# Graph and expert kernel: four groups of 800 destination columns, one product per edge column, lane one-hots on GpSimd, loads beside other stages

## The chip, the cores and the metric

The kernel runs on one core of a Trainium2 chip. The metric is device time in microseconds (us), the median of three runs. TensorE is called PE, VectorE DVE, ScalarE ACT, GpSimd POOL and SyncE SP.

## The reference

3125 nodes with 256 features and 50000 edges (`src`, `dst`; `dst` is sorted and crowds towards low numbers, since it is drawn as 3125 u²) go through four blocks, each added to x:

```python
edge_index = jnp.stack([src, dst])
x = x + _L0_gnn_ref(_layernorm(x), W0, b0, W1, b1, W2, b2, src, dst)   # three graph convolutions
x = x + _L0_ffn_ref(_layernorm(x)[None], ...)[0]                      # 16 experts, top 2
x = x + _L1_gnn_ref(_layernorm(x), W, Wl, Wr, b, edge_index)          # graph attention, 4 heads
x = x + _L1_ffn_ref(_layernorm(x)[None], ...)[0]                      # 8 experts, top 2
```

A graph convolution is `segment_sum((h * norm_src @ W)[src], dst) * norm_dst + b`. The attention gathers the row of `dst` for every edge, weights it with an exponential, and sums by `src`.

## The kernel before, in words

The kernel is a sequence of stages. Each is a block in which every engine has its own instruction list, ordered by semaphores; a stage begins when all engines have left the one before. SBUF holds x, and one large tensor `big` that the stages share.

**setup** (lines 202 to 247): SP loads `src` and `dst` (L208, L209), then x (L210, L213), then issues the `jobs`: convolution weights, bias rows and small expert tensors (L1376 to L1385, L2055). Only then does it wait for `src` and `dst`. POOL makes constants.

**place_edges** (L541 to L665) sorts edges. A bucket is one window of 128 sources and one group of destinations: 25 windows by 3 groups of 1152 make 75 buckets. Buckets are filled up to whole edge columns of 128 edges, EC = 480 columns in all. DVE makes one hot row per bucket (L602), PE sums them (L688), PE ranks each bucket (L703) and DVE picks the ranks (L636, 75 times). Then comes the place loop: for each of 400 source columns, PE carries 125 edges to their lane (partition) and column by a product of a lane one-hot (128 wide) and a column one-hot (EC wide). DVE makes the lane one-hots for 8 columns at once (L650) and each column one-hot, scaled with the destination (L654); ACT scales the lane one-hots with the source (L680); PE does two products per column, L713 and L715. DVE decodes both sums (L658 to L665).

**count_edges** (L750 to L833) makes the matrix of edge counts. For each of 480 edge columns, PE multiplies a one-hot of the source lane (`rows`) by a one-hot of the destination (`numbers`, 1152 wide), in three products of 384 (L798), into one of two PSUM regions of three banks. DVE makes `rows` for 8 columns (L773) and `numbers` one by one (L776). At the end of a bucket ACT copies the region out (L821), takes the row sum (L822) and clears the region (L825), and SP stores it to `counts` (L833). POOL reads the bucket of every column and grants it when its region has been cleared (L805 to L809).

**degrees**, **convolutions** (L916 to L1186) follow; the latter loads `counts` in blocks of 384 destination columns, 5 windows at a time, beside PE's products (L1047).

**mixture** (experts, twice): `prefetch` (L1394) is a stage in which ACT issues the loads of the expert weights into `big` (L1369) and nothing else runs; then moments (L1223), norm_dense (SP stores `xn_table`, L1263, five tiles in flight), choose, sort_whole, experts, combine. In the sort, DVE makes lane one-hots (L451) and column one-hots (L454), and POOL multiplies the lane one-hots (L467).

**gat_sum** (L1792 to L1956) is the attention: per edge column POOL issues one indirect gather of 128 rows (L1855), PE and DVE do the rest. **gat_finish** (L1963 to L2002) has POOL subtract 1 from x (L1978) while DVE works (L1994, L1995).

Of the kernel before, what the change touches and what calls it, by code (L numbers as in the profile page):

```python
# [30 lines left out]
P = 128  # L31
# [14 lines left out]
REGION = 3 * 512  # L46
# [8 lines left out]
GW = HD + 2 * HEADS  # L55
assert EP * EM == EDGES and TILES % RING == 0 and EM % RING == 0 and PM % RING == 0
# [42 lines left out]
def run(eng, turns, per, body):  # L99

    with eng.Fori(0, turns - 1) as i:
        for r in range(per):
            body(i, r, 2 * per)
    for r in range(per):
        body(turns - 1, r, per - r)
# [18 lines left out]
def allocate(nc, ctx):  # L126
# [17 lines left out]
    k.block_at = sb("block_at", [P, BLOCKS])  # L144
    k.place = sb("place", [P, TILES, 3], F16)
    k.zero_h = sb("zero_h", [P, BLOCK + 4], F16)
# [51 lines left out]
def setup(k, x, src, dst, edge_src, edge_dst, jobs):  # L198
# [3 lines left out]
    with ctx:  # L202
        loaded, made, cleared = sem("loaded"), sem("made"), sem("cleared")
        block = ctx.enter_context(nc.Block())

        @block.sync
        def _(sp):
            sp.dma_start(edge_src, src.rearrange("(p m) -> p m", p=EP)).then_inc(loaded, 16)  # L208
            sp.dma_start(edge_dst, dst.rearrange("(p m) -> p m", p=EP)).then_inc(loaded, 16)  # L209
            sp.dma_start(k.x[:, 0:TILES - 1, :],  # L210
                         x[0:(TILES - 1) * P, :].rearrange("(t p) d -> p t d", p=P)).then_inc(k.x_loaded, 16)
            sp.wait_ge(cleared, 1)
            sp.dma_start(k.x[0:LAST, TILES - 1, :], x[(TILES - 1) * P:NODES, :]).then_inc(k.x_loaded, 16)  # L213
            for job in jobs:
                job(sp)
            sp.wait_ge(loaded, 32)

        @block.vector
        def _(dve):
            dve.memset(k.x[:, TILES - 1, :], 0.0).then_inc(cleared, 1)  # L220
# [8 lines left out]
        def _(pool):  # L229
# [15 lines left out]
            link(pool.iota(k.block_at[:], pattern=[[P * TILES, BLOCKS]], base=0, channel_multiplier=0, **loose))  # L245
# [169 lines left out]
def sort_whole(k, s, batch):  # L415
# [8 lines left out]
    with ctx:  # L424
# [12 lines left out]
        block = ctx.enter_context(nc.Block())  # L437

# [63 lines left out]
class Slots:  # L502
# [6 lines left out]
    def __init__(self, k, ctx):  # L509
# [5 lines left out]
        self.row = sb("row", [P, EC], F16)  # L515
        self.owner = sb("owner", [1, EC], I32)
        self.bank = sb("bank", [1, EC], I32)
        self.ends = sb("ends", [1, BUCKETS], I32)
# [11 lines left out]
def place_edges(k, s):  # L530
# [10 lines left out]
    with ctx:  # L541
# [3 lines left out]
        lane_ready, laneb_ready, chunk_ready, used, placed = (  # L545
            sem(n) for n in ("lane_ready", "laneb_ready", "chunk_ready", "used", "placed"))
# [13 lines left out]
        int_a, int_b = edges(I32), edges(I32)  # L560
        win, part_b, dst_f, group, part_a = (edges() for _ in range(5))
# [19 lines left out]
        slot_a, slot_ab = ps[:, 6, 0:EC], ps[:, 7, 0:EC]  # L581
        turns = EM // (2 * batch)
        assert EM % (2 * batch) == 0
# [3 lines left out]
        def _(dve):  # L587
# [7 lines left out]
            link(dve.scalar_tensor_tensor(group, dst_f, float(2 * GROUP), group, ALU.is_ge, ALU.add))  # L595
            link(dve.scalar_tensor_tensor(part_a, group, -float(GROUP), dst_f, ALU.mult, ALU.add))
            link(dve.tensor_scalar(part_a, part_a, 1.0, None, ALU.add))
# [28 lines left out]
            link(dve.tensor_scalar(region[:], s.owner[:], 1, None, ALU.bitwise_and))  # L626
# [16 lines left out]
            link(dve.tensor_copy(lane, int_b))  # L643
            shape = [EP, batch, P]
            number = k.iota_h[0:EP, 0:P].unsqueeze(1).to_broadcast(shape)
# [11 lines left out]
            number, tmp = s.number[:], k.dst_local[:, 0:EC]  # L657
            link(dve.tensor_copy(number, slot_a))  # L658
            link(dve.tensor_scalar(tmp, number, 1.0, None, ALU.max))
            link(dve.reciprocal(tmp, tmp))  # L660
            link(dve.tensor_tensor(s.row[:], slot_ab, tmp, ALU.mult))
            link(dve.tensor_copy(k.dst_local[:, 0:EC], s.row[:]))
# [76 lines left out]
def count_edges(k, s, counts):  # L739
# [9 lines left out]
    with ctx:  # L749
# [54 lines left out]
        def _(pool):  # L804
            with pool.Fori(0, EC // batch) as i:  # L805
                owner = chunk_values(k, pool, s.owner, i * batch, batch, 1, BUCKETS)
                for r in range(batch):
                    pool.wait_ge(evacuated, owner[r])
                    pool.sem_inc(granted, 1)  # L809
# [1291 lines left out]
```

## Time and profile before

| quantity | value |
|---|---|
| median of 3 runs | 3095.73 us (3095.14 to 3096.07) |
| profiled execution | 3096.22 us, its span 3094.5 us, mean granted clock 0.843 |
| PE busy | 2353.1 us (76%) |
| PE weight loads | 1842.4 us (60%) |
| DVE busy | 1738.4 us (56%) |
| ACT busy | 785.0 us (25%) |
| POOL busy | 831.5 us (27%) |

A busy share is an average over stages with different limits; the rows further down are read by stage. The 1.7 us between span and execution lie around the first and last instruction.

### The profile page before, as it was taken

The numbers are of one execution on the slowest core, as the hardware profiler recorded it, in microseconds if no ns is written. First come the engines' busy times: TensorE is split into PE (matmuls) and PEld (weight loads), VectorE is DVE, ScalarE is ACT, GpSimd is POOL, SyncE is SP. The second block draws the span as 40 slices with busy tenths as digits, with TensorE's granted clock in tenths as the row PEclk, the third lists the DMA queues.
The fourth block names the chain that finished last, engine by engine and source line by source line (L and its number), as shares of the span: only waits on it lengthen the run. The fifth ranks groups of instructions, "written<-read, shape, count | busy, mean of one in ns | idle before, by whom it ended". The sixth has DMA issues, their size and how long they took to land. (4 is left out here: it accounts for less than half of the span.)

```text
span 3094.5 us, 55297 instructions
## 1 busy us (share of the span) xinstructions
PE 2353.1 (76%) x14877; PEld 1842.4 (60%) x14878; DVE 1738.4 (56%) x4418; ACT 785.0 (25%) x2194; POOL 831.5 (27%) x845
## 2 busy tenths in 40 slices
PE   3898777757998999994459982487787877048994
PEld 1343444335887887884359961476676665047992
DVE  4999888774332332220653336567777765764334
ACT  0387555522111111000133332211111110133331
POOL 0000000013001001000033235277777773213216
PEclk8799999988999999997579985678888777558995
DMA  3000222223323333335212221011111137312224
GB/s 68 0 0 0 66 74 70 74 74 108 112 92 101 111 117 94 97 98 181 88 42 69 72 66 57 21 30 30 29 29 29 30 27 18 109 43 63 68 61 128
DMA packets 157534, 204.76 MB, mean 66 GB/s; under 512 B 46162, under 2 KB 117380, under 8 KB 157412
## 3 DMA queue, kind: packets, MB, share of 16 engines
q1 hardware_dynamic: 107156, 115.36, 12.1%
q0 software_dynamic: 31632, 62.59, 10.3%
q10 hardware_dynamic: 18624, 25.17, 2.4%
q8 instruction: 79, 1.29, 0.2%
q14 instruction: 43, 0.35, 0.0%
HBM read 139.28 MB, written 63.27 MB: 65 GB/s over the span
## 5 line engine op out<-in xcount | busy, mean ns | idle before, releaser
L1047 PE MATMUL ps<-big 128*128 128x256 bf16 (+1 forms) x5625 | 638.1, 274 | 18.7 <-DMA big<-convs_held 18.7
L1047 PEld LDWEIGHTS ps<-big 128*128 128x128 f16 x5625 | 551.9, 98 | 93.8 <-DMA big<-convs_held 19.5
L1855 POOL DMA_INDIRECT gat_sum_msg<-gat_table,gat_sum_idx x480 | 457.5, 953 | 222.8 <-issue 143.5
L1887 PE MATMUL ps<-big,gat_sum_hot 128*128 128x260 f32 x960 | 311.1, 480 | 112.4 <-DVE big L1943 112.3
L1887 PEld LDWEIGHTS ps<-big,gat_sum_hot 128*128 128x128 f32 x960 | 213.0, 239 | 188.5 <-DVE big L1943 153.4
L798 PE MATMUL ps<-big 128*128 128x384 f16 (+1 forms) x1440 | 262.6, 335 | 72.0 <-POOLq L809 49.1
L798 PEld LDWEIGHTS ps<-big 128*128 128x128 f16 x1440 | 141.3, 98 | 193.7 <-issue 118.4
L1943 DVE TENSOR_TENSOR big<-big,ps 128x260 f32 x480 | 204.0, 425 | 76.5 <-issue 38.7
L1604 PEld LDWEIGHTS ps<-moe_experts_x_t,moe_experts_w 128*128 128x128 f32 x1920 | 229.1, 196 | 4.9 <-issue 1.9
L1604 PE MATMUL ps<-moe_experts_x_t,moe_experts_w 128*128 128x128 f32 x1920 | 229.7, 279 | 1.1 <-DVE moe_experts_x_t L1557 1.1
L1615 PE MATMUL ps<-big,moe_experts_hid_t 128*128 x960 | 217.8, 380 | 3.3 <-ACT moe_experts_hid_t L1540 3.3
L776 DVE TENSOR_SCALAR big<-iota_h,slots_number 128x1152 f16<-128x1152 f16 x480 | 211.3, 516 | 0.0
L1519 POOL DMA_INDIRECT moe_experts_rows<-xn_table,moe_experts_idx x120 | 129.5, 1079 | 285.9 <-ACT moe_experts_idx L1545 248.9
L1540 ACT ACTIVATE moe_experts_hid_t<-ps,moe_b_t 128x128 f32<-128x128 f32 x480 | 136.8, 370 | 274.1 <-PE ps L1604 274.0
L1615 PEld LDWEIGHTS ps<-big,moe_experts_hid_t 128*128 128x128 f32 x960 | 177.7, 190 | 26.4 <-issue 4.7
L985 POOL DMA_INDIRECT big<-counts,alias_count_at x9 | 8.3, 917 | 668.9 <-issue 668.9
L993 POOL DMA_DIRECT2D pieces<-big x75 | 59.6, 959 | 444.9 <-DVE big L1126 426.5
L1561 DVE COPY moe_experts_w<-big 128x1024 f32 x124 | 86.1, 694 | 159.3 <-PE ps L1604 157.0
L1822 ACT COPY big<-ps 128x512 f32<-128x512 f32 x120 | 66.6, 587 | 410.9 <-PE ps L1870 410.7
L1879 PEld LDWEIGHTS ps<-big 128*128 128x128 f32 x960 | 145.5, 235 | 33.5 <-issue 30.6
L1178 DVE SCALAR_TENSOR_TENSOR convs_v<-ps,deg_in,conv_b 128x256 f32<-128x256 f32 x75 | 36.3, 484 | 220.0 <-PE ps L1047 218.4
L715 PE MATMUL ps<-big 125*128 125x480 f16 x400 | 147.6, 369 | 16.0 <-ACT big L680 16.0
(345 smaller groups left out, 3363.2 us busy)
## 6 DMA issues: line engine op xcount, KB each, us to landing
big<-counts SPq DMA_DIRECT2D x120, 480.0 KB, 4.4
counts<-big SPq DMA_DIRECT2D x75, 288.0 KB, 2.3
big<-in_L_ffn_w ACTq DMA_DIRECT2D x8, 2048.0 KB, 18.6
y_table<-moe_experts_y SPq DMA_DIRECT2D x120, 128.0 KB, 2.0
pieces<-big POOLq DMA_DIRECT2D x75, 192.0 KB, 2.6
big<-in_L_ffn_W ACTq DMA_DIRECT2D x4, 2048.0 KB, 17.2
gat_sum_msg<-gat_table,gat_sum_idx POOLq DMA_INDIRECT x480, 2.4
xn_table<-moe_gate_xn SPq DMA_DIRECT2D x50, 128.0 KB, 1.7
```

Of the source, the lines that this page charges most:

```text
L715: last = pe.matmul(slot_ab, lane_b[:, h, r, :], chunks[:, h, r, :], start=False, stop=False, skip_group_check=True)
L776: dve.tensor_scalar(numbers[:, h * batch + r, 0:GROUP], k.iota_h[:, 0:GROUP], s.number[:, bass.ds(i * (2 * batch) + (h * batch + r), 1)], ...
L798: last = pe.matmul(flat[:, bass.ds(here[n % batch] + j * 512, width)], rows[:, n // batch % 2, n % batch, :], numbers[:, n % (2 * batch), ...
L1047: last = pe.matmul(sums[u % 2][:, 0:width], adj[:, jj % 2, w, i * P:(i + 1) * P], part[:, n % 2, q, w, 0:width], start=(w == 0 and q == 0) ...
L1519: pool.indirect_dma_start(out=rows[:, r, :], out_offset=None, in_=xn_table[:, :], in_offset=bass.IndirectOffsetOnAxis(ap=idx[:, r:r + 1], ...
L1540: last = act.activation(hid_t[:, r % 2, f * P:(f + 1) * P], ps[:, 4 + r % 2, f * P:(f + 1) * P], func, bias=moe.b1_t[:, bass.ds(mine[r], 1 ...
L1604: last = pe.matmul(ps[:, 4 + r % 2, f * P:(f + 1) * P], w1[:, r % 2, h * FF + f * P:h * FF + (f + 1) * P], x_t[:, r % 2, h * P:(h + 1) * P ...
L1615: last = pe.matmul(ps[:, 6 + r % 2, 0:D], hid_t[:, r % 2, f * P:(f + 1) * P], w2[:, :, f * D:(f + 1) * D], start=(f == 0), stop=(f == KF - 1))
L1855: pool.indirect_dma_start(out=msg[:, g, c, :], out_offset=None, in_=table[:, :], in_offset=bass.IndirectOffsetOnAxis(ap=idx[:, g, c:c + 1] ...
L1879: last = pe.matmul(left[:, c * HEADS:(c + 1) * HEADS], hot_t[:, g % 2, c, :], rows[:, bass.ds(windows[c], 1), HD + HEADS:GW], start=True, ...
L1887: pe.matmul(sums[c], hot[:, g, c, :], val[:, g % 2, c, :], start=True, stop=True).then_inc(summed, 1)
L1943: dve.tensor_tensor(here, here, sums[c], ALU.add).then_inc(added, 1)
```

## The change

- Groups: 4 of 800 destinations (100 buckets), EC = 496. `counts` becomes one row per source of 3200 numbers; a store writes 800 columns of one window, and the convolutions' loads take 384 columns of a row for each of 5 windows.
- place_edges: POOL makes the lane one-hots one column at a time, times a power of two that holds the source lane. The destination sits in the column one-hot as 1024 + number, so one product per column carries both, and the decoding takes exponent and mantissa apart. ACT has no part in it.
- count_edges: two products of 400 per edge column instead of three of 384; four PSUM regions of two banks; four store buffers; POOL makes `rows` one column at a time, up to three batches ahead, and grants four columns at a time; SP tells ACT that a bucket is full.
- The loads of x and the `jobs` go from setup to SP in place_edges. The stage `prefetch` is gone: SP issues the first expert weights in moments, choose and sort_whole, two, two and four loads, and the second ones, four loads, in gat_sum.
- Loops of one instruction list over a total that isn't a multiple of the turn are written out.

```diff
-GROUPS, GROUP = 3, 1152
+GROUPS, GROUP = 4, 800
+HALF = GROUP // 2
+REGIONS, REGION = 4, 2 * 512
 BUCKETS = TILES * GROUPS
-EC = -(-((EDGES + BUCKETS * P) // P) // 32) * 32
-BLOCK, BLOCKS = GROUP // 3, GROUPS * 3
+EC = -(-((EDGES + BUCKETS * P) // P) // 16) * 16
+BLOCK, BLOCKS = 3 * P, -(-TILES // 3)
+MANTISSA = 1024
...
-def setup(k, x, src, dst, edge_src, edge_dst, jobs):
+def load_nodes(k, eng, x):
...
+def setup(k, src, dst, edge_src, edge_dst):
...
             sp.dma_start(edge_dst, dst.rearrange("(p m) -> p m", p=EP)).then_inc(loaded, 16)
-            sp.dma_start(k.x[:, 0:TILES - 1, :],
-                         x[0:(TILES - 1) * P, :].rearrange("(t p) d -> p t d", p=P)).then_inc(k.x_loaded, 16)
-            sp.wait_ge(cleared, 1)
-            sp.dma_start(k.x[0:LAST, TILES - 1, :], x[(TILES - 1) * P:NODES, :]).then_inc(k.x_loaded, 16)
-            for job in jobs:
-                job(sp)
             sp.wait_ge(loaded, 32)
...
-def place_edges(k, s):
+def place_edges(k, s, jobs):
...
-            link(dve.tensor_scalar(part_b, int_b, 1.0, None, ALU.add))
+            link(dve.tensor_scalar(power, int_b, 63.0, 8388608.0, ALU.add, ALU.mult))
...
+            for g in range(2, GROUPS):
+                link(dve.scalar_tensor_tensor(group, dst_f, float(g * GROUP), group, ALU.is_ge, ALU.add))
...
-            link(dve.tensor_scalar(part_a, part_a, 1.0, None, ALU.add))
+            link(dve.tensor_scalar(part_a, part_a, float(MANTISSA), None, ALU.add))
...
-            with dve.Fori(0, turns) as i:
-                for h in range(2):
-                    cols = bass.ds(i * (2 * batch) + h * batch, batch)
-                    dve.wait_ge(used, i * 2 + (h + 1))
-                    dve.tensor_tensor(lane_hot[:, h], number, lane[:, cols].unsqueeze(2).to_broadcast(shape),
-                                      ALU.is_equal).then_inc(lane_ready, 1)
-                    for r in range(batch):
-                        one = bass.ds(i * (2 * batch) + (h * batch + r), 1)
-                        dve.tensor_scalar(chunks[:, h, r, :], k.iota_h[0:EP, 0:EC], chunk[:, one], part_a[:, one],
-                                          ALU.is_equal, ALU.mult).then_inc(chunk_ready, 1)
+            dve.tensor_copy(lane, int_b).then_inc(located, 1)
+            for n in range(batches):
+                if n >= 2:
+                    dve.wait_ge(used, n - 1)
+                for r in range(batch):
+                    one = slice(n * batch + r, n * batch + r + 1)
+                    dve.tensor_scalar(chunks[:, n % 2, r, :], k.iota_h[0:EP, 0:EC], chunk[:, one], part_a[:, one],
+                                      ALU.is_equal, ALU.mult).then_inc(chunk_ready, 1)
             dve.wait_ge(placed, 1)
...
+            link(dve.tensor_copy(s.number[:], slot))
+            link(dve.tensor_scalar(low, bits, 23, None, ALU.logical_shift_right))
+            link(dve.tensor_scalar(number, low, -float(72), 0.0, ALU.add, ALU.max))
+            link(dve.tensor_scalar(s.row[:], number, -1.0, None, ALU.add))
+            link(dve.tensor_scalar(low, bits, 13, MANTISSA - 1, ALU.logical_shift_right, ALU.bitwise_and))
+            link(dve.tensor_copy(s.number[:], low))
+            link(dve.tensor_tensor(k.dst_slot[:], s.number[:], s.group_at[:], ALU.add))
+
+        @block.gpsimd
+        def _(pool):
+            pool.wait_ge(located, 1)
+            for n in range(EM):
+                if n >= 2 * batch and n % batch == 0:
+                    pool.wait_ge(used, n // batch - 1)
+                pool.tensor_scalar(lane_p[:, n // batch % 2, n % batch, :], k.iota_h[0:EP, 0:P], lane[:, n:n + 1],
+                                   power[:, n:n + 1].bitcast(F32), ALU.is_equal, ALU.mult).then_inc(lane_ready, 1)
 
         @block.sync
         def _(sp):
+            for job in jobs:
+                job(sp)
             sp.wait_ge(col_ready, 1)
...
+            for n in range(EM):
+                h, r = n // batch % 2, n % batch
+                pe.wait_ge(chunk_ready, n + 1)
+                pe.wait_ge(lane_ready, n + 1)
+                last = pe.matmul(slot, lane_p[:, h, r, :], chunks[:, h, r, :], start=False, stop=False, skip_group_check=True)
...
+            for n in range(EC):
+                if n >= 2 * batch and n % batch == 0:
+                    dve.wait_ge(built, n - batch)
+                dve.tensor_scalar(numbers[:, n % (2 * batch), 0:GROUP], k.iota_h[:, 0:GROUP], s.number[:, n:n + 1], None,
+                                  ALU.is_equal).then_inc(number_ready, 1)
+
+        @block.gpsimd
+        def _(pool):
+            def make_rows(b):
+                if b >= ROWS:
+                    pool.wait_ge(built, (b - ROWS + 1) * batch)
+                for r in range(batch):
+                    n = b * batch + r
+                    pool.tensor_scalar(rows[:, b % ROWS, r, :], k.iota_h[:, 0:P], s.row[:, n:n + 1], None,
+                                       ALU.is_equal).then_inc(row_ready, 1)
+
+            def grant(b):
+                for need in chunk_values(k, pool, s.need, 2 * b, 2, 1, BUCKETS):
+                    pool.wait_ge(evacuated, need)
+                    pool.sem_inc(granted, 1)
...
+                pe.wait_ge(row_ready, n + 1)
                 pe.wait_ge(number_ready, n + 2)
-                pe.wait_ge(granted, n + 1)
-                for j in range(3):
...
+                if n % 4 == 0:
+                    pe.wait_ge(granted, n // 4 + 1)
+                for j in range(2):
...
+                act.wait_ge(full, b + 1)
...
+                sp.dma_start(table[:, w, g * GROUP:(g + 1) * GROUP], stage[:, b % STAGES, :]).then_inc(stored[b % STAGES], 16)
...
-                                 table[j, :, c * STEP:(c + 1) * STEP, 0:width]).then_inc(fetched[jj % 2][c], 16)
+                                 table[:, c * STEP:(c + 1) * STEP, j * BLOCK:j * BLOCK + width]).then_inc(fetched[jj % 2][c], 16)
...
+def load_beside(block, jobs):
+
+    @block.sync
+    def _(sp):
+        for job in jobs:
+            job(sp)
...
-    prefetch(k, moe.name + "_weights", loads)
-    moments(k, moe.name + "_ln", k.x)
+    moments(k, moe.name + "_ln", k.x, loads=loads[0:2])
...
+        choose(k, moe, softmax_first, key[:], node[:], valid[:], loads[2:4])
...
+            sort_whole(k, s, 5, loads[4:])
...
-                [lambda eng, w=w: load_experts(k, eng, moe0, w, 0, E0) for w in range(2)])
+                [lambda sp, w=w, g=g: load_experts(k, sp, moe0, w, g, g + 4) for g in range(0, E0, 4) for w in range(2)])
...
+        gat_sum(k, gat_table, gat_rows, acc, k.big[:, E1 * 2048:E1 * 2048 + TILES * D],
+                [lambda sp, w=w: load_experts(k, sp, moe1, w, 0, E1) for w in range(2)])
```

## Rows read from the trace of the kernel before

**Rows 1.** Windows: stage bounds, length, busy us (instructions) per engine, PE clock, DMA.
```profile
core 0: us, PE busy (x) PEld busy (x) DVE busy (x) ACT busy (x) POOL busy (x), PEclk, DMA share, GB/s
117.60:302.40 184.80, 168.32 (x802) 78.40 (x802) 181.80 (x450) 152.40 (x425) 0.00 (x0) 0.99 0.00 0
309.90:649.30 339.40, 264.72 (x1446) 142.00 (x1446) 279.14 (x541) 170.89 (x225) 0.00 (x0) 0.96 0.21 66
1430.40:1469.80 39.40, 0.00 (x0) 0.00 (x0) 0.00 (x0) 0.00 (x0) 0.00 (x0) 0.54 0.98 337
1988.00:2632.90 644.90, 511.51 (x2400) 419.02 (x2400) 448.35 (x1200) 84.52 (x241) 457.51 (x480) 0.79 0.24 28
```

**Rows 2.** Timeline, setup's end: start us, us, engine, line, operation, count, idle before.
```profile
5.21 0.18 POOL L247 IOTA place<- 128x25 f16 x1
...
27.16 3.07 SPq L1385 DMA_DIRECT2D moe_b_sb<-in_L_ffn_b  x1
30.84 0.37 DVE L589 TENSOR_SCALAR big<-big 125x400 int32<-125x400 int32 x1 [29.16 <-PEq L202]
```

**Rows 3.** Timeline of DVE, the bucket rows and the picks of ranks.
```profile
37.11 13.09 DVE L602 TENSOR_SCALAR big<-big 125x400 f16<-125x400 f16 x75
...
66.98 1.09 DVE L636 COPY_PREDICATED big<-big,ps 125x400 f32<-125x400 uint16 x2 [0.20 <-PE ps L703]
68.27 1.09 DVE L636 COPY_PREDICATED big<-big,ps 125x400 f32<-125x400 uint16 x2 [0.20 <-PE ps L703]
```

**Rows 4.** Timeline of DVE, a batch of the place loop and the decoding's reciprocal.
```profile
120.16 1.22 DVE L650 TENSOR_TENSOR big<-iota_h,big 125x1024 f16<-125x1024 f16 x1
121.30 2.60 DVE L654 TENSOR_SCALAR big<-iota_h,big 125x480 f16<-125x480 f16 x8
...
303.60 3.15 DVE L660 RECIPROCAL dst_local<-dst_local 128x480 f32<-128x480 f32 x1
```

**Rows 5.** Timeline of DVE, a batch of the count loop.
```profile
391.19 1.23 DVE L773 TENSOR_TENSOR big<-iota_h,slots_row 128x1024 f16<-128x1024 f16 x1 [1.69 <-PE ps L798]
392.34 3.52 DVE L776 TENSOR_SCALAR big<-iota_h,slots_number 128x1152 f16<-128x1152 f16 x8
395.83 1.22 DVE L773 TENSOR_TENSOR big<-iota_h,slots_row 128x1024 f16<-128x1024 f16 x1
```

**Rows 6.** Groups by line in the count stage: count, busy us, mean ns, idle before.
```profile
L798 PE MATMUL ps<-big 128*128 128x384 f16 (+1 forms) x1440 | 262.6, 335 | 72.0 <-POOLq L809 49.1 <-DVE big L776 10.2 <-issue 6.7
L825 ACT CAST ps<-zero_h 128x1155 f32<-128x1155 f16 x75 | 84.4, 1126 | 6.8 <-ACT row_sums L822 0.4
L821 ACT CAST big<-ps 128x1152 uint16<-128x1152 f32 x75 | 83.7, 1116 | 171.6 <-PE ps L798 171.3
```

**Rows 7.** Timeline of the experts' sort, DVE and POOL side by side.
```profile
1553.67 0.38 DVE L454 TENSOR_SCALAR moe_sort_chunks<-iota_h,moe_chunk 128x64 f16<-128x64 f16 x2
...
1553.67 1.87 DVE L454 TENSOR_SCALAR moe_sort_chunks<-iota_h,moe_chunk 128x64 f16<-128x64 f16 x5
...
1553.95 1.25 POOL L467 TENSOR_TENSOR moe_sort_both<-moe_sort_lane_hot,moe_part_b 128x640 f16<-128x640 f16 x1 [40.61 <-DVE moe_sort_lane_hot L451]
```

**Rows 8.** The line query on the sort's DVE line: duration ns minimum, median, maximum.
```profile
L454 DVE TENSOR_SCALAR moe_sort_chunks<-iota_h,moe_chunk x100: 226/229/1306, 1553.7 to 2790.8; 128x64 f16<-128x64 f16 x50, 128x56 f16<-128x56 f16 x50
```

**Rows 9.** POOL's own operations: two timeline rows of setup, and the line query on L1978.
```profile
1.14 0.29 POOL L233 TENSOR_SCALAR_AFFINE_SELECT ident<-ones 128x128 f32<-128x128 f32 x1
...
L1978 POOL TENSOR_SCALAR x_sb<-x_sb x5: 3471/4215/4383, 2633.2 to 2649.4; 128x1280 f32<-128x1280 f32 x5
```

**Rows 10.** Timeline of DVE in gat_finish, beside and after POOL's five operations.
```profile
2641.83 4.28 DVE L1994 TENSOR_TENSOR big<-big,gat_finish_inv 128x1280 f32<-128x1280 f32 x1
2646.14 4.16 DVE L1995 TENSOR_TENSOR big<-big,gat_finish_b 128x1280 f32<-128x1280 f32 x1
...
2654.53 1.49 DVE L1995 TENSOR_TENSOR big<-big,gat_finish_b 128x1280 f32<-128x1280 f32 x1
```

**Rows 11.** Timeline of the two prefetch stages, ACT's queue.
```profile
1431.72 37.71 ACTq L1369 DMA_DIRECT2D big<-in_L_ffn_w  x8
...
2678.36 14.97 ACTq L1369 DMA_DIRECT2D big<-in_L_ffn_W  x4
```

**Rows 12.** Timeline of POOL in gat_sum: two gathers that follow each other.
```profile
1990.46 0.95 POOL L1855 DMA_INDIRECT gat_sum_msg<-gat_table,gat_sum_idx  x1 [0.30 <-issue]
1991.71 0.95 POOL L1855 DMA_INDIRECT gat_sum_msg<-gat_table,gat_sum_idx  x1 [0.30 <-issue]
```

**Rows 13.** DMA issues on the page: KB each, us from issue to landing.
```profile
big<-counts SPq DMA_DIRECT2D x120, 480.0 KB, 4.4
counts<-big SPq DMA_DIRECT2D x75, 288.0 KB, 2.3
```

More of the change, by code:

```diff
@@ L45 @@
 PIECES = 3
-REGION = 3 * 512
 HW = D + 4
@@ L96, in loop, with run @@
         self.n = start + count * per
-def run(eng, turns, per, body):
-    with eng.Fori(0, turns - 1) as i:
+def run(eng, total, per, body):
+    turns = (total - per) // per
+    with eng.Fori(0, turns) as i:
         for r in range(per):
             body(i, r, 2 * per)
-    for r in range(per):
-        body(turns - 1, r, per - r)
+    for n in range(turns * per, total):
+        body(n // per, n % per, total - n)
 def bank(r):
@@ L412, in owners, with sort_whole @@
     return values
-def sort_whole(k, s, batch):
+def sort_whole(k, s, batch, loads):
     nc = k.nc
@@ new lines, in _ @@
+        @block.gpsimd
[11 more added lines that the diff above has]
+                    pool.sem_inc(granted, 1)
+            make_rows(0)
+            grant(0)
+            for b in range(1, ROWS - 1):
+                make_rows(b)
+            for b in range(batches):
+                if b + 1 < batches:
+                    grant(b + 1)
+                if b + ROWS - 1 < batches:
+                    make_rows(b + ROWS - 1)
@@ L813, in _ @@
             for b in range(BUCKETS):
-                here = ps[:, 3 * ((b + 1) % 2):3 * ((b + 1) % 2) + 3, :]
-                if b < BUCKETS - 1:
-                    act.wait_ge(built, chunk_values(k, act, s.ends, b, 1, 1, EC)[0] + 2 * batch)
-                else:
-                    act.wait_ge(built, EC + 2 * batch)
-                if b >= 2:
-                    act.wait_ge(stored[b % 2], 16 * (b // 2))
-                act.copy(stage[:, b % 2, :].rearrange("p (j d) -> p j d", d=BLOCK), here[:, :, 0:BLOCK]).then_inc(staged, 1)
@@ L822, in _ @@
-                act.copy(s.sums[:, b:b + 1], here[:, 2, BLOCK:BLOCK + 1]).then_inc(copied, 1)
+                first = 2 * ((b + 1) % REGIONS)
+                here, mine = ps[:, first:first + 2, :], stage[:, b % STAGES, :].rearrange("p (j d) -> p j d", d=HALF)
+                act.wait_ge(full, b + 1)
+                if b >= STAGES:
+                    act.wait_ge(stored[b % STAGES], 16 * (b // STAGES))
+                act.copy(mine, here[:, :, 0:HALF]).then_inc(staged, 1)
+                act.copy(s.sums[:, b:b + 1], here[:, 1, HALF:HALF + 1]).then_inc(copied, 1)
@@ L839 @@
+            for b in range(BUCKETS):
+                if b < BUCKETS - 1:
+                    sp.wait_ge(built, chunk_values(k, sp, s.ends, b, 1, 1, EC)[0])
+                else:
+                    sp.wait_ge(built, EC)
+                sp.sem_inc(full, 1)
+                if b:
+                    store(b - 1)
+            store(BUCKETS - 1)
+            for j in range(STAGES):
+                sp.wait_ge(stored[j], 16 * len(range(j, BUCKETS, STAGES)))
 class Alias:
@@ L1200, in _, with moments @@
         pool.wait_ge(added, 1)
-def moments(k, name, src, loaded=None, row=None):
+def moments(k, name, src, loaded=None, row=None, loads=()):
     nc = k.nc
@@ L1388, with choose @@
 SMALL_LOADS = 64
-def prefetch(k, name, jobs):
-    ctx, sem, sb = phase(k, name)
-    with ctx:
-        block = ctx.enter_context(k.nc.Block())
-        @block.scalar
-        def _(act):
-            for job in jobs:
-                job(act)
-def choose(k, moe, softmax_first, key, node, valid):
+def load_beside(block, jobs):
[3 more added lines that the diff above has]
+            job(sp)
+def choose(k, moe, softmax_first, key, node, valid, loads):
     nc = k.nc
@@ L1417, in choose @@
         wide = [P, TILES, e]
+        load_beside(block, loads)
         @block.gpsimd
@@ L1780, in _, with gat_sum @@
                 dve.tensor_copy(w_all[:, half, HD:HD + 8], ps[:, 2, half * 8:half * 8 + 8]).then_inc(done, 1)
-def gat_sum(k, table, rows, acc, room):
+def gat_sum(k, table, rows, acc, room, loads):
     nc, ps = k.nc, k.ps
@@ L2082, in build @@
         mixture(k, moe1, xn_table, y_table, ACT.Gelu, True, k.x[:], False,
-                [lambda eng, w=w: load_experts(k, eng, moe1, w, 0, E1) for w in range(2)], out)
+                [], out)
 def kernel(**inputs):
```

208 lines of the change are left out of this document (77 added, 131 removed).

## The prediction

> **What bounds the kernel now.** No engine is busy throughout, so I read stage by stage: first the windows [rows 1], then the timeline around each edit. The place loop lasts 184.8 us and DVE is busy for 181.8 of them: DVE sets it. A batch of 8 source columns is one L650 of 1.22 us and eight L654 [rows 4]. The count stage lasts 339.4 us with DVE busy 279.1 and PE 264.7 [rows 1]: DVE's batch takes 395.83 − 391.19 = 4.64 us [rows 5], and 60 such batches make 278; the other 61 us are friction at bucket ends, where PE waits 49.1 us for POOL's grant [rows 6]. Before the place stage DVE stands idle for 29.16 us, until SP has issued its last small load [rows 2]. Two prefetch stages have no engine at work: ACT's queue issues loads for 37.71 and 14.97 us [rows 11]. In gat_sum POOL's gathers follow each other every 1.25 us [rows 12]; 480 of them are 602 of the stage's 644.9 us [rows 1].
>
> **The change, part by part**, in us against the profiled execution (3096.2, of which the span is 3094.5; the median of the runs is 0.5 lower).
>
> *Setup.* SP waits for `src` and `dst` alone. They are issued by 1.6; POOL's constants end at 5.4 [rows 2]; nothing shows when the two landed, and the nearest row is 4.4 us from issue to landing for 480 KB [rows 13]. I let the place stage begin at 7.0 instead of 30.84: **−23.8** (bounds −20 and −25). The moved loads, 28 us of SP's queue, then run beside the place stage; SP must have issued them before it copies the two extra rows to `hot`. That copy is ready some 30 us into the stage, so they just fit; if they don't, up to 5 us is lost there.
>
> *More buckets.* 25 more L602 at 13.09/75 = 0.175 [rows 3] and one more comparison of 0.6: **+5.0**. 25 more L636: two pairs start 1.29 apart, 0.645 each [rows 3]: **+16.1**.
>
> *The decoding* loses the reciprocal of 3.15 [rows 4] and is otherwise of the same length: **−3.3**.
>
> *The place loop.* L650 leaves DVE, ACT leaves altogether, PE's products halve. What is left on DVE is one L654 per column, (2.60 − 0.50)/7 = 0.30 apart [rows 4]. New is a POOL TENSOR_SCALAR of 128 elements per column. What does it cost, and can it run beside DVE's?
>
> The price: POOL's shortest operations in this trace need about 0.16 before the elements count (0.18 for 25 elements, [rows 2]). On that, an affine_select of 128 takes 0.29 (1.0 ns per element) and TENSOR_SCALAR on 1280 float32 at least 3.47 (2.6 ns per element) [rows 9]; the half-precision product of 640 in the sort takes 1.25 (1.7 ns per element) [rows 7]. For 128 elements that is 0.29, 0.49 and 0.38. I take 0.38, since that row has the operand type and is between the ends, and keep the ends.
>
> Beside DVE: in the sort, L454 takes 0.229 in the median but up to 1.306 [rows 8], and the long one is the one under which POOL's 1.25 runs. Two free L454 start 0.38 − 0.23 = 0.15 apart, so five would take 0.83, yet five take 1.87 [rows 7]: a POOL operation of 1.25 cost DVE 1.04. In gat_finish DVE's operation takes 1.49 alone and 4.16 to 4.28 beside POOL's of 4.2 [rows 10, 9]. So the two engines exclude each other, save for an overlap: 1.25 − 1.04, some 0.2, in the sort; and 3.47 + 1.49 − 4.2 = 0.76 in gat_finish, half of DVE's operation, which here would be 0.15. I take 0.19. A column then costs 0.30 + 0.38 − 0.19 = 0.49, and 400 cost 198: **+13**. PE's one product and ACT are far below that.
>
> *The count loop.* L773 leaves DVE. L776 is spaced (3.52 − 0.52)/7 = 0.43 for 1152 elements [rows 5] and L454 0.15 for 64 [rows 7], 0.26 ns per element, so 0.34 for 800. With POOL: 0.34 + 0.38 − 0.19 = 0.53 per column, 262 for 496 columns. ACT's share of a bucket, two copies of 1.12 [rows 6] and the row sum, becomes about 0.83 + 0.17 + 0.83 = 1.8, so 184 in all: hidden. Friction, 61 with two regions, should fall to some 15 with four. 277 against 339.4: **−62**. Queued behind POOL's grants are its next `rows`; three batches lie ahead, so a grant that waits is felt by PE only after some 12 us. With POOL at 0.29 or 0.49 per operation the two loops together give −129 or +50 instead of my −49.
>
> *Prefetch.* Both stages go, less the step into the next: −38.2 and −15.4, **−53.6** [rows 11]. Their transfers need cover: at 337 GB/s [rows 1] the two 2 MB loads in moments take 12.4, that stage is 12 long, so `xn_table` stores queued behind them on SP lose at most 5; six more lie beside choose and sort (66 us together). The four loads in gat_sum compete with the first gathers for some 28 us: **+2** (0 to 10).
>
> *gat_sum.* 16 more gathers at 1.25 on the engine that sets the stage [rows 12]: **+20.1**.
>
> *Costed at nothing:* the convolutions' loads in pieces of 768 bytes. The stores before were already of that piece and 288 KB landed in 2.3 [rows 13], which makes 3.8 for 480 KB, against 4.4 now, and PE never waited for them. One heavy-row gather instead of nine is no worse.
>
> Sum: −23.8 + 5.0 + 16.1 − 3.3 + 13 − 62 − 53.6 + 2 + 20.1 = −86.5, so 3009.7: I predict **3010**.
>
> What the Trainium skill says against this change: SBUF — State Buffer, section "Who interferes with whom", calls the pair of ports that DVE and GpSimd share an exclusive lock, under which the second to issue fully blocks for the whole instruction. The trace agrees in kind: 1.306 against 0.229 for the same DVE operation [rows 8]. Taken to the letter it leaves no overlap, which is the first rival. GPSIMD Engine Reference, section 3.1, gives 2.6 cycles per element at 1.2 GHz; an estimate from that page would be 0.44 for 128 elements with the fixed 0.16, and the total 54 higher.
>
> **The rivals.**
>
> 1. *Slower: the whole of both operations adds up.* Place 0.30 + 0.38 = 0.68 and count 0.34 + 0.38 = 0.72 per column; 896 columns cost 0.19 more each, +170, and the total is 3180. The change loses from the point where a column costs 0.10 more than I take (86.5/896), that is, with half of the overlap gone or POOL at 0.48. For it: 4.2 beside 1.49 in gat_finish looks like a sum. Against: the sort's 1.04 for 1.25. 17%.
> 2. *No exclusion for such short operations.* Then POOL's 0.38 alone paces both loops: place 152 (−33), count 188 + 15 (−136), total 2890. For it: each operation is shorter than the spacing, and buffers of 16 columns let them slip past each other. Against: rows 7, 8 and 10. 12%.
> 3. *PE's clock drops.* PE would be busy for 0.33 of 0.53 in the count, after 0.78 of the stage with clock 0.96 now; gat_sum has 0.79 busy at a mean clock of 0.79 [rows 1]. At 1.2 GHz an 801-wide product pair takes 0.67, count stays at about 339, and the total is 3072. The place loop doesn't feel it (0.41 under 0.49). 9%.
>
> **How the numbers follow.** Forecast 3010 with 62%, its own range 2930 to 3100 (POOL at 0.29 gives 2930, at 0.49 gives 3109). The range for 8 in 10 is 2895 to 3125: it leaves out most of rival 1 above (about 11%) and the rest of rival 2 below (about 8%). What a measurement of this kernel can tell from no change is about 0.2%, 6 us. Faster by more: 60 of the 62, all of rivals 2 and nearly all of 3, 80%. Within it 3%, slower 17%.
>
> **What would show it.** The place stage should begin near 7 us. In the place loop, POOL's operations should be near 0.38 and DVE's L654 should show two lengths, a free one and one longer by POOL's; columns should be 0.49 apart and the loop near 198 us. The count stage should last near 277 with hardly any wait for POOL's grants. No empty stages before the experts, experts' first products not waiting for weights, gat_sum near 665. If POOL's operations come at 0.5 or more apart while DVE shows no long ones, POOL's own price was my error; if DVE's are all free and columns are 0.38 apart, the exclusion was. The prediction is wrong above all if the price of one POOL operation is, since each 0.1 us is 90 us.

## The result, and the profile after

The changed kernel takes 3201.07 us (median of 4 runs, 3198.93 to 3202.55) against 3095.9 for the kernel before: a ratio of 1.0338, 95% interval 1.032 to 1.0356. It is slower by 105 us where 86.5 less was forecast. The profiled execution took 3202.02 us, with a span of 3200.3.

The windows of the changed kernel, by stage: constants and first loads, the place stage up to its loop, the place loop, the count stage, gat_sum. Columns as in [rows 1].

```profile
core 0: us, PE busy (x) PEld busy (x) DVE busy (x) ACT busy (x) POOL busy (x), PEclk, DMA share, GB/s
0.00:6.60 6.60, 0.00 (x0) 0.01 (x1) 0.76 (x8) 0.02 (x1) 3.53 (x14) 1.00 0.18 61
6.60:114.60 108.00, 81.97 (x213) 33.39 (x213) 89.61 (x242) 0.00 (x0) 0.00 (x0) 0.64 0.24 46
114.60:429.00 314.40, 227.79 (x399) 41.41 (x399) 165.68 (x401) 0.00 (x0) 314.16 (x400) 0.50 0.00 0
434.50:789.00 354.50, 232.99 (x1000) 110.11 (x1000) 209.61 (x497) 169.97 (x301) 351.24 (x496) 0.85 0.16 59
2087.00:2754.10 667.10, 524.58 (x2480) 429.40 (x2480) 462.88 (x1240) 86.94 (x249) 472.95 (x496) 0.79 0.29 40
```

POOL is busy for 314.16 of 314.40 us in the place loop and for 351.24 of 354.50 in the count stage. DVE, which set the place loop before and most of the count stage ([rows 1]: 181.8 of 184.8 and 279.1 of 339.4), is down to 53% and 59%. The timeline shows the place loop as one unbroken row of POOL, and DVE in bursts of 8 with gaps:

```profile
114.84 314.29 POOL L675 TENSOR_SCALAR big<-iota_h,big 125x128 bf16<-125x128 f16 x400 [109.98 <-DVE big L650]
...
149.79 0.87 DVE L656 TENSOR_SCALAR big<-iota_h,big 125x496 f16<-125x496 f16 x2
153.63 3.32 DVE L656 TENSOR_SCALAR big<-iota_h,big 125x496 f16<-125x496 f16 x8 [2.96 <-PE ps L713]
159.91 0.58 DVE L656 TENSOR_SCALAR big<-iota_h,big 125x496 f16<-125x496 f16 x1 [2.96 <-PE ps L713]
```

That is 314.29/400 = 0.786 us per column; [rows 4] had 3.7 for 8 on DVE. Between 156.95 and 159.91 DVE issues nothing, and POOL's operations follow each other no faster:

```profile
156.80 3.90 POOL L675 TENSOR_SCALAR big<-iota_h,big 125x128 bf16<-125x128 f16 x5
```

Five in 3.90 are 0.78 each, without DVE for most of them. The prediction had named a sign for this: POOL's operations 0.5 or more apart while DVE shows no long ones mean that POOL's own price was the error. The duration of one operation in ns (minimum, median, maximum), DVE's and POOL's:

```profile
L656 DVE TENSOR_SCALAR big<-iota_h,big x400: 398/430/585, 114.6 to 420.3; 125x496 f16<-125x496 f16 x134
L675 POOL TENSOR_SCALAR big<-iota_h,big x400: 783/792/1044, 114.8 to 428.3; 125x128 bf16<-125x128 f16 x134
```

No DVE operation of the loop is longer than 0.585 us, so none waited for a whole POOL operation. In the count stage, by line:

```profile
L777 POOL TENSOR_SCALAR big<-iota_h,slots_row 128x128 f16<-128x128 f16 x496 | 351.2, 727 | 5.4 <-POOLq L546 5.4
L813 PE MATMUL ps<-big 128*128 128x400 f16 x992 | 230.4, 395 | 119.3 <-POOLq L783 88.1 <-DVE big L767 21.2 <-POOL big L777 10.0
L767 DVE TENSOR_SCALAR big<-iota_h,slots_number 128x800 f16<-128x800 f16 x496 | 209.6, 493 | 137.1 <-PE ps L813 136.0 <-PEq L546 0.6
```

POOL's rows take 351.2/496 = 0.71 each. PE's wait for grants rose from 49.1 [rows 6] to 88.1, where the prediction expected hardly any: the grants stand in the queue of an engine that is never free.

The other parts came out as worked out. The moved loads and the place of the first prefetch stage:

```profile
6.60 0.37 DVE L594 TENSOR_SCALAR big<-big 125x400 int32<-125x400 int32 x1 [4.92 <-PEq L212]
...
1569.05 0.43 DVE L1199 TENSOR_TENSOR x_sb<-x_sb,convs_v 128x256 f32<-128x256 f32 x1
1570.87 1.01 SPq L1383 DMA_DIRECT2D big<-in_L_ffn_w  x2
1570.91 1.41 DVE L1237 BATCH_NORM_STATS2 moe_ln_stats<-x_sb 128x6 f32<-128x256 f32 x4 [1.44 <-PEq L197]
```

DVE starts on the edges at 6.60 instead of 30.84 [rows 2], and 1.4 us instead of 39.6 lie between convolutions and the first experts' moments.

| part | forecast | measured |
|---|---|---|
| setup | −23.8 | −24.2 |
| place stage up to its loop | +21.1 | +21.2 (108.0 against 86.8) |
| place loop | +13 | +131 (first L656 to decoding, 315.7 against 184.8) |
| decoding | −3.3 | −3.2 |
| count stage | −62 | +15 (354.2 against 339.2) |
| prefetch stages | −53.6 | −53.5 |
| gat_sum | +22.1 | +22.4 |

The remaining −3 lie mostly in the first experts (516.0 us against 518.0). The two loops miss by 195 us, which is more than the whole miss of 192.

### The profile page after: what moved, and what is told of

It is laid out like the page before. It is cut to its first block and busy times, and to the rows that moved or that the text cites. A ratio compares the mean times of both kernels' runs of the same rounds, so it can differ in the third digit from the quotient of the medians.

```text
span 3200.3 us, 51214 instructions
## 1 busy us (share of the span) xinstructions
PE 2413.2 (75%) x14159; PEld 1791.6 (56%) x14160; DVE 1680.9 (53%) x4415; ACT 634.5 (20%) x1853; POOL 1504.4 (47%) x1747
## 5 line engine op out<-in xcount | busy, mean ns | idle before, releaser
L1060 PEld LDWEIGHTS ps<-big 128*128 128x128 f16 x5625 | 552.3, 98 | 94.6 <-DMA big<-convs_held 19.8
L1865 POOL DMA_INDIRECT gat_sum_msg<-gat_table,gat_sum_idx x496 | 472.9, 954 | 226.7 <-issue 148.7
L1899 PE MATMUL ps<-big,gat_sum_hot 128*128 128x260 f32 x992 | 321.2, 479 | 118.6 <-DVE big L1955 118.4
L675 POOL TENSOR_SCALAR big<-iota_h,big 125x128 bf16<-125x128 f16 x400 | 314.3, 798 | 110.0 <-DVE big L650 110.0
L777 POOL TENSOR_SCALAR big<-iota_h,slots_row 128x128 f16<-128x128 f16 x496 | 351.2, 727 | 5.4 <-POOLq L546 5.4
L813 PE MATMUL ps<-big 128*128 128x400 f16 x992 | 230.4, 395 | 119.3 <-POOLq L783 88.1
L713 PE MATMUL ps<-big 125*128 125x496 f16 x400 | 228.4, 571 | 88.3 <-DVE big L656 46.5
L767 DVE TENSOR_SCALAR big<-iota_h,slots_number 128x800 f16<-128x800 f16 x496 | 209.6, 493 | 137.1 <-PE ps L813 136.0
L813 PEld LDWEIGHTS ps<-big 128*128 128x128 f16 x992 | 109.1, 110 | 240.6 <-issue 189.6
L656 DVE TENSOR_SCALAR big<-iota_h,big 125x496 f16<-125x496 f16 x400 | 165.6, 483 | 140.5 <-PE ps L713 140.5
L713 PEld LDWEIGHTS ps<-big 125*128 125x128 bf16 x400 | 41.5, 104 | 275.2 <-DVE big L656 139.5
```

The source lines that it names most:

```text
L656: dve.tensor_scalar(chunks[:, n % 2, r, :], k.iota_h[0:EP, 0:EC], chunk[:, one], part_a[:, one], ALU.is_equal, ALU.mult).then_inc(chunk_re ...
L675: pool.tensor_scalar(lane_p[:, n // batch % 2, n % batch, :], k.iota_h[0:EP, 0:P], lane[:, n:n + 1], power[:, n:n + 1].bitcast(F32), ALU.i ...
L713: last = pe.matmul(slot, lane_p[:, h, r, :], chunks[:, h, r, :], start=False, stop=False, skip_group_check=True)
L767: dve.tensor_scalar(numbers[:, n % (2 * batch), 0:GROUP], k.iota_h[:, 0:GROUP], s.number[:, n:n + 1], None, ALU.is_equal).then_inc(number_ ...
L777: pool.tensor_scalar(rows[:, b % ROWS, r, :], k.iota_h[:, 0:P], s.row[:, n:n + 1], None, ALU.is_equal).then_inc(row_ready, 1)
L813: last = pe.matmul(flat[:, bass.ds(here[n % batch] + j * 512, width)], rows[:, n // batch % ROWS, n % batch, :], numbers[:, n % (2 * batch ...
```

## The experiments

**Theory A** (formed from the trace of after): a POOL TENSOR_SCALAR of 128 elements costs 0.58 us by itself with one comparison, 0.775 with comparison and multiplication. That alone paces the loops; DVE matters only in the count stage. **Theory B** (my first rival): POOL's price is near 0.38, and the exclusion of DVE and POOL adds DVE's time to it.

**Price.** A stage of its own in the changed kernel, after the convolutions, with a line per form:

```diff
+            for r in range(N):
+                pool.tensor_scalar(dst[:, r, cut], k.iota_h[:, cut], two[:, 0:1], None, ALU.is_equal).then_inc(done, 1)
+            pool.wait_ge(done, N)
+            for r in range(N):
+                pool.tensor_scalar(dst[:, r, cut].bitcast(BF16), k.iota_h[:, cut], two[:, 0:1], two[:, 1:2], ALU.is_equal, ALU.mult).then_inc(done, 1)
...
+            for r in range(2 * N):
+                dve.tensor_scalar(wide[:, r, 0:800], k.iota_h[:, 0:800], two[:, 0:1], None, ALU.is_equal).then_inc(wrote, 1)
```

> A stage of its own stands between the convolutions and the first experts and does nothing for the output; it adds its own length to the time. In it POOL runs 16 operations of each of nine forms with no other engine at work, then the same forms beside DVE. Theory (POOL's own price): the comparison of 128 half-precision elements with one pointer scalar comes at a spacing of 0.58 to 0.60 us, the one with two operations and two pointer scalars into bf16 at 0.77 to 0.79, with DVE silent; beside a DVE TENSOR_SCALAR of 800 half-precision elements the first rises to about 0.9, beside DVE copies out of PSUM it stays at 0.59. Rival (exclusion makes the length): alone, both forms are near 0.38 and only beside DVE do they reach 0.7 to 0.8. The forms with 16 and 512 elements give the fixed part and the slope: the theory of my prediction (0.16 fixed and 1.7 ns per element) gives 0.19 and 1.03; if the fixed part is the large one, 16 elements take over 0.4.

The timeline of POOL, then of DVE. L1402: one comparison, pointer; L1405: with multiplication, into bf16; L1408: comparison with a constant; L1411: float32; L1414: addition; L1417 and L1420: 512 and 16 elements; L1423 and L1427: products; L1430, L1433, L1436: L1402, L1405, L1402 again, with DVE beside them.

```profile
1573.65 9.27 POOL L1402 TENSOR_SCALAR big<-iota_h,big 128x128 f16<-128x128 f16 x16 [205.99 <-DVE big L1376]
1583.03 12.39 POOL L1405 TENSOR_SCALAR big<-iota_h,big 128x128 bf16<-128x128 f16 x16
1595.50 7.91 POOL L1408 TENSOR_SCALAR big<-iota_h 128x128 f16<-128x128 f16 x16
1603.52 9.25 POOL L1411 TENSOR_SCALAR big<-big 128x128 f32<-128x128 f32 x16
1612.86 9.29 POOL L1414 TENSOR_SCALAR big<-iota_h,big 128x128 f16<-128x128 f16 x16
1622.25 24.62 POOL L1417 TENSOR_SCALAR big<-iota_h,big 128x512 f16<-128x512 f16 x16
1646.95 4.67 POOL L1420 TENSOR_SCALAR big<-iota_h,big 128x16 f16<-128x16 f16 x16
1651.71 29.69 POOL L1423 TENSOR_TENSOR big<-iota_h,big 128x1024 f16<-128x1024 f16 x16
1681.48 6.18 POOL L1427 TENSOR_TENSOR big<-iota_h,big 128x128 f16<-128x128 f16 x16
1687.76 13.08 POOL L1430 TENSOR_SCALAR big<-iota_h,big 128x128 f16<-128x128 f16 x16
1700.94 12.87 POOL L1433 TENSOR_SCALAR big<-iota_h,big 128x128 bf16<-128x128 f16 x16
1713.92 9.25 POOL L1436 TENSOR_SCALAR big<-iota_h,big 128x128 f16<-128x128 f16 x16
...
1689.66 11.03 DVE L1379 TENSOR_SCALAR big<-iota_h,big 128x800 f16<-128x800 f16 x27
1700.95 12.66 DVE L1383 TENSOR_SCALAR big<-iota_h,big 128x496 f16<-128x496 f16 x32 [0.26 <-POOL big L1430]
1713.93 15.49 DVE L1388 CAST big<-ps 128x400 f16<-128x400 f32 x32 [0.32 <-POOL big L1433]
1729.45 5.49 DVE L1392 TENSOR_SCALAR big<-iota_h,big 128x800 f16<-128x800 f16 x16
```

(The view of DVE starts at 1690, so 27 of the 32 operations of L1379 are in its first line.) Divided by 16: 0.58 for the comparison, 0.775 with the multiplication, both with DVE silent. Theory B's 0.38 is out. 512 elements take 1.54, 16 take 0.29: 1.25 more for 496 elements is 2.5 ns per element, and 0.25 is fixed. The pointer costs 0.09 of it (0.49 for L1408), and the second operation with its second pointer, into bf16, 0.19; the three weren't taken apart here. Float32 in place of half precision and addition in place of comparison cost nothing (L1411, L1414). Products are cheaper: 0.39 for 128 elements, 1.86 for 1024. Beside DVE's 800-wide operation the comparison takes 13.08/16 = 0.82, 0.24 more; beside DVE copies out of PSUM it stays at 0.58. The form of the place loop rises by 0.03 only (0.80). Two sizes were expected otherwise: about 0.9 beside DVE, and over 0.4 for 16 elements if the fixed part was the large one; 0.82 and 0.29 came.

**No DVE.** In both loops DVE makes only the first 16 one-hots, and PE reuses them:

```diff
+                if n >= 2:
+                    continue
                 for r in range(batch):
...
-                pe.wait_ge(chunk_ready, n + 1)
+                pe.wait_ge(chunk_ready, min(n + 1, 2 * batch))
...
+                if n >= 2 * batch:
+                    continue
                 dve.tensor_scalar(numbers[:, n % (2 * batch), 0:GROUP], k.iota_h[:, 0:GROUP], s.number[:, n:n + 1], None,
```

> DVE makes only the first 16 column one-hots of each of the two loops and PE reuses them; the placing of edges and the counts are then not those of the reference, and destinations are clamped so that the gathers stay inside their table. Everything POOL does is unchanged. Theory (POOL's own price): the place loop stays at 400 x 0.775 = 310 us against 314 in the changed kernel, and the count stage falls from 354 to about 496 x 0.59 + 10 = 300; total about 3140. Rival (exclusion): with DVE gone from the loops POOL runs at 0.38, the place loop takes 155 and the count stage 200; total near 2890.

The kernel took 3137.1 us (one run). Windows of the place loop and of the count stage:

```profile
114.60:425.50 310.90, 227.99 (x399) 41.47 (x399) 6.39 (x17) 0.00 (x0) 310.49 (x400) 0.50 0.00 0
431.00:722.50 291.50, 192.79 (x1000) 96.39 (x1000) 6.58 (x17) 169.89 (x301) 288.93 (x496) 0.99 0.20 71
```

With 6 us of DVE in each, the place loop still takes 311 us (after: 314) and the count stage 291.5. Theory A holds: POOL's own price makes the place loop, and DVE's presence costs POOL 4 us there and 351.2 − 288.9 = 62 in the count stage, 0.126 per column.

**One operation.** In the place loop POOL leaves out the multiplication:

```diff
-                pool.tensor_scalar(lane_p[:, n // batch % 2, n % batch, :], k.iota_h[0:EP, 0:P], lane[:, n:n + 1],
-                                   power[:, n:n + 1].bitcast(F32), ALU.is_equal, ALU.mult).then_inc(lane_ready, 1)
+                pool.tensor_scalar(lane_p[:, n // batch % 2, n % batch, :], k.iota_h[0:EP, 0:P], lane[:, n:n + 1],
+                                   None, ALU.is_equal).then_inc(lane_ready, 1)
```

> In the place loop POOL's operation only compares; the multiplication with the power of two that holds the source lane is left out, so source lanes are lost, and destinations are clamped to stay inside the gathers' table. DVE's and PE's work is as in the changed kernel. Theory (the loop is POOL's own price): it falls from 314 us to 400 x 0.60 = 240, since the comparison alone comes every 0.58 us and the one with multiplication every 0.775. Rival (exclusion with DVE makes the length): DVE's operations are the same, so the loop stays within 10 us of 314.

3134.2 us (one run). The window of the place loop:

```profile
113.40:365.20 251.80, 227.74 (x399) 41.63 (x399) 148.31 (x400) 0.00 (x0) 251.68 (x400) 0.50 0.00 1
```

251.8 against 314.4, with all of DVE's work still there. It is 0.63 per column rather than the 0.60 expected, 0.05 above the comparison's own price; that DVE's work beside it is the cause wasn't tried. POOL still writes bf16 here, so the output type is at most 0.05 of the 0.19 above.

**Lane one-hots back to DVE,** in both loops (both_dve) and in the place loop alone (place_dve). ACT scales with the power:

```diff
+                dve.tensor_tensor(lane_hot[:, n % 2], k.iota_h[0:EP, 0:P].unsqueeze(1).to_broadcast([EP, batch, P]),
+                                  lane[:, n * batch:(n + 1) * batch].unsqueeze(2).to_broadcast([EP, batch, P]),
+                                  ALU.is_equal).then_inc(hot_made, 1)
...
+                act.activation(lane_p[:, n // batch % 2, n % batch, :], lane_hot[:, n // batch % 2, n % batch, :], ACT.Copy,
+                               scale=power[:, n:n + 1].bitcast(F32)).then_inc(lane_ready, 1)
...
+                if n % batch == 0:
+                    dve.tensor_tensor(rows[:, n // batch % ROWS], k.iota_h[:, 0:P].unsqueeze(1).to_broadcast(shape),
+                                      s.row[:, n:n + batch].unsqueeze(2).to_broadcast(shape), ALU.is_equal).then_inc(row_ready, batch)
```

> The changed kernel with the one-hots by lane back where they were: in the place loop DVE makes 8 of them at once and ACT scales them with the power of two; in the count loop DVE makes 8 rows at once and POOL only grants. The four groups, the one product per column, the four regions and the moved loads stay. Both theories: place loop 50 x (1.2 + 8 x 0.305) = 183 us against 314, count stage 62 x (1.2 + 8 x 0.34) + 15 = 258 against 354, total 3201 - 131 - 96 = 2974, faster than both kernels. If the four groups or the one product themselves cost something that POOL hides, the total stays above 3030.

> Only the place loop's one-hots by lane go back to DVE and ACT; POOL still makes the rows of the count loop. Both theories: 3201 - 131 = 3070; the count stage stays at 354.

both_dve: 2956.77 us, ratio to before 0.955 (0.9534 to 0.9566). place_dve: 3065.31, 0.9898 (0.9881 to 0.9914). Windows of both_dve, place loop with decoding and count stage:

```profile
114.60:303.30 188.70, 122.06 (x401) 38.53 (x401) 187.67 (x457) 122.30 (x400) 0.00 (x0) 0.98 0.00 1
303.70:544.50 240.80, 194.14 (x1000) 96.45 (x1000) 238.01 (x559) 167.57 (x300) 0.00 (x0) 0.99 0.24 86
```

So the rest of the change is worth 139 us, and the one-hots on POOL cost 3201.07 − 2956.77 = 244, 136 in the place loop and 109 in the count stage. DVE is busy for 238 of the count stage's 240.8 us: the friction of 61 us is down to 3. The expectation of 2974 was 17 too long, all of it in the count stage (258 expected), mostly the 15 for friction. place_dve, expected at 3070, came within 5.

**Regions.** both_dve with a grant for each column (reg4_each), and with two regions besides (reg2_each):

```diff
-                for need in chunk_values(k, pool, s.need, 2 * b, 2, 1, BUCKETS):
+                for need in chunk_values(k, pool, s.owner, batch * b, batch, 1, BUCKETS):
...
-                if n % 4 == 0:
-                    pe.wait_ge(granted, n // 4 + 1)
+                pe.wait_ge(granted, n + 1)
...
-REGIONS, REGION = 4, 2 * 512
+REGIONS, REGION = 2, 2 * 512
```

> The kernel both_dve with POOL granting each column by its own bucket, as before the change, in place of four at a time; four regions stay. POOL's queue needs some 3.6 us for 8 columns against DVE's 3.9, so the count stage stays at 241 to 250.

> reg4_each with two regions of PSUM instead of four. In the kernel before, two regions went with 61 us of friction over 75 buckets, 0.8 each; with 100 smaller buckets I expect 60 to 90 us, a count stage of 300 to 330. If it stays under 260, the four regions bring nothing and the friction before lay in the larger groups or in ACT reading POOL's and PE's progress itself.

reg4_each: 2957.01 us (one run), count stage 240.8, as in both_dve. reg2_each: 3044.09 (one run), with this window of the count stage and these waits:

```profile
303.50:630.90 327.40, 227.82 (x996) 105.66 (x996) 242.37 (x559) 168.29 (x300) 0.00 (x0) 0.87 0.17 63
...
DVE big L772 <- PE ps L804: 81.9, 46, 4.7
PE ps L804 <- POOLq L782: 80.9, 77, 2.6
```

With the same DVE work, the stage is 87 us longer, and DVE and PE wait for each other and for grants. The four regions remove all of it.

**Sharing.** In `half` POOL makes the rows of every second batch of the count loop; in `third`, on top, the lane one-hots of every third batch of the place loop, with four buffers.

```diff
-                if n % batch == 0:
+                if n % (2 * batch) == 0:
                     dve.tensor_tensor(rows[:, n // batch % ROWS], k.iota_h[:, 0:P].unsqueeze(1).to_broadcast(shape),
...
+                if b % 2 and b + 2 < batches:
+                    make_rows(b + 2)
```

> The kernel both_dve, but in the count loop POOL makes the rows of every second batch, one column at a time, and DVE those of the others. 248 operations of POOL at 0.8 to 0.9 are 200 to 220 us, under the stage's 241, so POOL doesn't pace it; what it costs DVE decides. By the run price, 32 DVE operations beside POOL took 13.0 us, 0.41 each against 0.34 free, so one POOL operation costs DVE 0.13: 248 x 0.13 = 32 us lost, 31 x 1.22 = 38 gained, count stage 235 (230 to 245), time within 0.3% of both_dve. Rival (the lock is held for the whole of POOL's operation): 248 x 0.58 = 144 lost, count stage near 345, time near 3060.

> The kernel half, and in the place loop POOL makes the scaled one-hots by lane of every third batch, DVE and ACT those of the others; four buffers for them instead of two. POOL's 128 operations at about 0.8 us are 102 us of a loop of 183, so they don't pace it if four buffers give the lead. DVE gains 16 x 1.22 = 20 us and loses, by what the run price shows for this pair of forms, little: 32 operations of 496 columns took 12.7 us beside POOL, 0.39 each against 0.305 free, 0.085 per DVE operation while POOL runs, 102/183 of 400 of them, 19 us. So by the measured prices it is a wash: loop 175 to 185 us, time 2945 to 2955. If the slots' own placing in time lets them slip past each other, up to 15 us are gained.

half: 2952.97 us, 0.9536 (0.952 to 0.9551), count stage 236.1. third: 2948.75, 0.9518 (0.9501 to 0.9535), place stage 290.7 against 294.9. Groups of half in the count stage:

```profile
L790 POOL TENSOR_SCALAR big<-iota_h,slots_row 128x128 f16<-128x128 f16 x247 | 231.4, 956 | 0.0
L775 DVE TENSOR_SCALAR big<-iota_h,slots_number 128x800 f16<-128x800 f16 x494 | 200.0, 479 | 0.0
```

DVE's operations cost 200.0/494 = 0.40 here against 172.2/496 = 0.35 in both_dve: of the 38 us that DVE is relieved of, 28 come back because it works beside POOL. The price measured beside DVE forecast this stage to 1 us; the rival that POOL holds DVE off for its whole operation would have given 345.

POOL's share was sized too small, though: 200 to 220 us expected, 231.4 measured, so POOL has no slack either; in `third` its 128 operations take 144.7 us, 1.13 each, where 0.8 was expected. The durations (ns, minimum, median, maximum) in `half` and one stretch of `third` show where that comes from:

```profile
L790 POOL TENSOR_SCALAR big<-iota_h,slots_row x248: 817/828/1883, 301.9 to 534.2; 128x128 f16<-128x128 f16 x124
L773 DVE TENSOR_TENSOR big<-iota_h,slots_row x31: 1204/1206/1248, 301.9 to 527.7; 128x1024 f16<-128x1024 f16 x31
...
150.74 1.86 POOL L697 TENSOR_SCALAR big<-iota_h,big 125x128 bf16<-125x128 f16 x1
150.82 1.21 DVE L657 TENSOR_TENSOR big<-iota_h,big 125x1024 f16<-125x1024 f16 x1
```

A POOL operation that meets DVE's product over 8 one-hots (L773, L657) takes 1.9 us instead of 0.8, while DVE's stays at its 1.21. Beside it POOL loses about 1.05 of the 1.21 us, and that makes up the difference: 248 × 0.81 + 31 × 1.05 = 233 us in `half`. In both loops of the changed kernel DVE has no such operation, so it plays no part there. The 4 us that each of the two steps gains are within what the two comparisons can tell apart; only both steps together (0.9518 against 0.955) come near to it.

## Why the prediction was wrong

- **Setup, more buckets, decoding, prefetch, gat_sum:** right, each to 0.5 us. The costs were counts times spacings of the same operation, or idle stretches, in rows 2, 3, 4, 11 and 12.
- **The price of one POOL operation** is the step that failed: "I take 0.38, since that row has the operand type and is between the ends". The runs show 0.58 in the count stage's form and 0.775 in the place loop's. Type was the wrong likeness: the half-precision row was a product of two tensors, and L1427 shows that this is the cheaper form (0.39). The row of the right instruction, TENSOR_SCALAR in gat_finish [rows 9], had the right slope, 2.6 ns per element against 2.5 measured, and its 0.49 for 128 elements is what a comparison with a constant costs (L1408). The kernel's forms have a pointer, which adds 0.09, and the second operation of the place loop was given no price at all. So the upper end of 0.49 lay below both forms: bounds taken from other forms weren't bounds.
- **The overlap with DVE** (0.19 per column) failed too, in the place loop. At the true price the rule gives 0.30 + 0.775 − 0.19 = 0.885 per column, 354 us; 314 were measured, 0.01 per column above POOL alone. In the count stage it gives 0.34 + 0.58 − 0.19 = 0.73 against 0.71 measured; there DVE adds 0.126 to POOL's time, near the rule's 0.15. A rule that fits one loop and misses the other isn't shown to be right. It came from pairs in which one engine held the other nearly throughout, and the pairs in these two loops don't do that.
- **Rival 1** gave 3180, close to 3201, by a mechanism that the runs refute: columns of 0.68 and 0.72 as sums of two engines' time. The place loop is POOL alone (311 us with DVE idle), so the closeness is luck. Its turning point, POOL at 0.48, was passed by both prices.
- **Rival 3**, the falling clock of PE, is seen but costs nothing here: 0.85 in the count stage from 0.96, and 0.50 in the place loop from 0.99 [rows 1]. PE at that clock needs 0.57 per column of the place loop (228 us for 400) and is hidden behind POOL's 0.79.
- **Friction** of 15 us was too much for four regions: 3 with DVE setting the stage, and 87 more with two.
- **The exclusive lock.** Where the rule of the Trainium skill (SBUF — State Buffer, "Who interferes with whom") says that the second to issue fully blocks for the whole instruction, the runs differ by pair. They agree for a DVE operation with two tensors from SBUF, beside which POOL's operation grows from 0.8 to 1.9 us, though in the stretch shown POOL's record starts 0.08 before DVE's and DVE isn't the one that waits. They don't agree for the pair that the change puts side by side: with 0.58 of POOL alone and two DVE operations of 0.34, the three take 0.82, not 1.26. Beside DVE copies from PSUM POOL stays at 0.58.
- **The rate per element.** The estimate in the prediction from the Trainium skill (GPSIMD Engine Reference, section 3.1), 0.44, was nearer than my 0.38 and still short of 0.58. The section gives its 2.6 cycles, by its 1.2 GHz an estimate of 2.2 ns, for TENSOR_TENSOR; measured are 1.6 ns per element for that and 2.5 for TENSOR_SCALAR.

With POOL at its true prices and all other terms as they stood, the sum would have been 354 − 184.8 = +169 for the place loop and 496 × 0.73 + 15 − 339.4 = +38 for the count stage, in all +170 instead of −86.5. The measured +106 lies 64 below that: 38 from the overlap in the place loop, 23 from overlap and friction in the count stage, 3 from the rest. So the missed price alone turns the sign, and part of it was made good by an error the other way.

## What to carry to other kernels

Price an operation that moves to another engine from rows of the same instruction form, fixed part and pointer scalars included, and give each further ALU operation its own price. Where the trace has none and the operation runs hundreds of times, that price is the forecast, and the range must reach well past rows of other forms. One operation on 8 one-hots at once on DVE (1.2 us, 0.15 each) beats single ones on POOL (0.58 to 0.78) even when DVE is the engine that sets the stage. Where both share such work, look for DVE operations on two tensors: in `half` POOL lost about 1 us to each of them.

## What the runs showed of the hardware

- A POOL TENSOR_SCALAR with one pointer scalar costs 0.25 us and 2.5 ns per element (0.29, 0.58 and 1.54 us at 16, 128 and 512); float32 or half precision, addition or comparison make no difference. A constant in place of the pointer saves 0.09, a second operation with its pointer, into bf16, adds 0.19 at 128 elements.
- DVE's half-precision TENSOR_SCALAR of 800 elements and POOL's of 128 slow each other in part: POOL's from 0.58 to 0.82, DVE's from 0.34 to 0.41. With DVE's of 496 elements and POOL's two-operation form, POOL's goes from 0.775 to 0.80, DVE's from 0.32 (eight take 2.62 in both_dve) to 0.40.
- DVE's TENSOR_TENSOR of 1024 half-precision elements holds POOL's TENSOR_SCALAR up for about 1.05 of its 1.21 us and isn't slowed itself (1.21 with and without POOL). In the experts' sort it was a POOL product of 1.25 that held a DVE operation for 1.08 [rows 7, 8]. In both cases one side is an operation on two tensors; whether that is the condition wasn't tried.
